# Layer products in strips of 32 columns, three VectorE operations moved to ScalarE and GpSimd, and a new plan

### What is the reference?

```python
x = x + s4_block(layernorm(x))      # f, i, o = sigmoid(x W + b), s = tanh(x Ws + bs); h = f*h + i*s over time; norm(x + o*h)
x = x + ffn(layernorm(x))           # r = sigmoid(xr Wr); out = r * (relu(xk Wk)**2 @ Wv)
x = x + attention(layernorm(x))     # 16 heads of 16, causal, softmax; then Wo
x = x + ffn(layernorm(x))           # the same weights; x is 4096 tokens x 256, float32
```

### Which lines change?

The layers' products (not the transposes) are computed in four matmuls of 32 columns each in place of one of 128. For units from 4 on, ScalarE writes q and k whole to a buffer in SBUF and GpSimd subtracts the first part to make the second, which VectorE did from PSUM. For the 26 feed-forward passes that aren't at the ends, ScalarE copies kv out of PSUM, and GpSimd computes 1 + tanh and its product with kv, which VectorE did in one operation. The plan's constants are others, and it counts the layers' products as of pv's division.

```diff
+COLUMNS = 32
-MOST = {"max": 4, "scores": 5, "job": 5}
-KEPT = 1
+MOST = {"max": 4, "scores": 6, "job": 6}
+KEPT = 2
-AHEAD = 36199
-LEAD = 18.25
-NEAR = 0
-SOON, TWO = 0, -3100
+AHEAD = 8143525455
+LEAD = 1691.422
+NEAR = 3900
+SOON, TWO = 0, -5800
-WORTH = {"max": 3000, "dve": 1.6, "scores": 2950, "act": 1.953, "half": -2700, "pv": 1200, "stay": -11650,
-         "two": -5450, "ring": -8700, "last": -10200, "job": -900, "age": 0.001, "same": 2700, "after": -4350,
-         "rest": 1050}
+WORTH = {"max": 2976.2, "dve": 1.61812, "scores": 2432.1, "act": 1.50601, "half": -12750.9, "pv": -310.2,
+         "stay": -32869.7, "two": -45412.6, "ring": -39217.0, "last": -15882.7, "job": 1849.5, "age": 0.0,
+         "same": 15033.8, "after": 272.8, "rest": 1343.6}
-TOGETHER = 100
-EXPS_SINCE = 28
-DIVISION = {"shift": "pv"}
+TOGETHER = 200
+EXPS_SINCE = 30
+DIVISION = dict.fromkeys(("shift", "f", "i", "s", "o", "r", "k", "kv", "q", "kk", "v", "proj"), "pv")
...
+                elif op[0] in ("p.q1", "p.kk1"):
...
+                    nc.gpsimd.tensor_tensor(parts[:, 1], a_whole, parts[:, 0], ALU.subtract)\
+                        .then_inc(part1_ready[n], 1)
+                elif op[0] == "r.affine":
...
+                    nc.gpsimd.tensor_scalar(f_n, f_n, 1.0, 1.0, ALU.mult, ALU.add).then_inc(r_affine, 1)
+                elif op[0] == "p.rkv":
...
+                    nc.gpsimd.tensor_tensor(f_n, f_n, f_kv, ALU.mult).then_inc(rkv_ready, 1)
...
+                elif op[0] == "kv.copy":
...
+                    act.activation(f_kv, bank_tok(BANK["kv", u, f]), ACT.Copy).then_inc(kv_copied, 1)
...
+                elif op[0] in ("q.full", "kk.full"):
...
+                    for e in range(CT):
+                        ins = act.activation(a_whole[:, e], bank_chan(BANK[n, u])[:, e], ACT.Identity,
+                                             bias=cols[:, COL["aq" if n == "q" else "ak"], e:e + 1])
+                    ins.then_inc(whole_ready[n], 1)
...
             def channels_out(b, w, src, e):
                 for k in range(CT):
-                    ins = nc.tensor.matmul(bank_chan(b)[:, e], w[:, k, e * P:(e + 1) * P], src[:, k],
-                                           start=(k == 0), stop=(k == CT - 1))
+                    for c in range(0, P, COLUMNS):
+                        ins = nc.tensor.matmul(bank_chan(b)[c:c + COLUMNS, e],
+                                               w[:, k, e * P + c:e * P + c + COLUMNS], src[:, k],
+                                               start=(k == 0), stop=(k == CT - 1))
                 return ins
 
             def tokens_out(b, w, src, j):
                 for k in range(CT):
-                    ins = nc.tensor.matmul(bank_tok(b)[:, j], src[:, k, j * P:(j + 1) * P], w[:, k],
-                                           start=(k == 0), stop=(k == CT - 1))
+                    for c in range(0, P, COLUMNS):
+                        ins = nc.tensor.matmul(bank_tok(b)[c:c + COLUMNS, j],
+                                               src[:, k, j * P + c:j * P + c + COLUMNS], w[:, k],
+                                               start=(k == 0), stop=(k == CT - 1))
                 return ins
```

More of the change, by code:

```diff
@@ L74, in gates_late, with parts_late @@
 def gates_late(u):
+    return u >= EARLY
+def parts_late(u):
     return u >= EARLY
@@ L109 @@
             "s.tanh": 780, "o.tanh": 780, "r.tanh": 480, "k.relu": 480, "q.part0": 780, "kk.part0": 780,
-            "v.copy": 500, "shift.copy": 480, "oT": 490, "square": 480, "x3.copy": 480, "z.copy": 480, "act.load_k": 2800},
+            "v.copy": 500, "shift.copy": 480, "oT": 490, "square": 480, "kv.copy": 480, "q.full": 780, "kk.full": 780, "x3.copy": 480, "z.copy": 480, "act.load_k": 2800},
     "DVE": {"ln.stats": 660, "ln.mean": 140, "is": 620, "scan": 1320, "y": 700, "z": 620, "mixk": 830, "mixr": 830,
@@ L115 @@
     "POOL": {"ln.norm": 2550, "z.norm": 5100, "rstd": 1100, "f.affine": 600, "x+beta": 1290, "diff": 1250, "k2": 1050,
-             "x2": 1290, "x2+bo": 1290, "p.x3": 1290, "p.z": 1290, "mask": 650, "i.affine": 617, "p.is": 1290, "o.affine": 617, "p.y": 1400, "scale.raise": 1100, "prev": 250, "p.mixk": 2400, "p.mixr": 2400, "consts": 6800},
+             "x2": 1290, "x2+bo": 1290, "p.x3": 1290, "p.z": 1290, "r.affine": 617, "p.rkv": 1290, "p.q1": 1290, "p.kk1": 1290, "mask": 650, "i.affine": 617, "p.is": 1290, "o.affine": 617, "p.y": 1400, "scale.raise": 1100, "prev": 250, "p.mixk": 2400, "p.mixr": 2400, "consts": 6800},
     "SP": {"load_x": 500, "store_x2": 500, "store_q": 1000, "store_k": 1000, "load_k": 2800, "load_q": 2800,
@@ L125 @@
           ("prepare",): 21000, ("halve.v",): 21000}
[L126 to L129, removed]
+READER = {"x1T.copy": "x1T", "f.tanh": "f", "i.tanh": "i", "s.tanh": "s", "o.tanh": "o", "z": "yT", "z.copy":
+          "yT", "ffnT.copy": "ffnT", "r.tanh": "r", "k.relu": "k", "r*kv": "kv", "kv.copy": "kv", "x3T.copy":
+          "x3T", "q.part1": "q", "q.full": "q", "kk.full": "kk", "kk.part1": "kk", "v.copy": "v", "aT.copy":
+          "aT", "x3": "proj", "x3.copy": "proj", "shift.copy": "shift", "norm": "out", "scale.bound": "bound",
+          "bo.add": "bo"}
 def followed():
@@ L206, in followed @@
         op(("ln.stats", u, LN_A), x2(u, FIRST), normalized(u - 1, LN_A))
-        normalize(u, LN_A, ("x3T", u - 1))
+        normalize(u, LN_A, ("x3T", u - 1), *([("p.kk1", u - 1)] if parts_late(u - 1) else []))
         op(("x3T", u), normalized(u, LN_A), ("v", u - 1, 1))
@@ L213, in followed @@
             op((n + ".part0", u), (n, u, 1))
-            op((n + ".part1", u), (n + ".part0", u))
-            op((parts, u), (n + ".part1", u))
+            if parts_late(u):
+                op((n + ".full", u), (n + ".part0", u), *([("p.q1", u)] if n == "kk" else []))
+                op(("p." + n + "1", u), (n + ".full", u))
+                op((parts, u), ("p." + n + "1", u))
+            else:
+                op((n + ".part1", u), (n + ".part0", u))
+                op((parts, u), (n + ".part1", u))
         op(("v", u, 0), ("x3T.copy", u))
@@ L256, in followed @@
             op(("kv", u, f, 1), ("kv", u, f, 0))
-            op(("r*kv", u, f), ("kv", u, f, 1), ("r.tanh", u, f), *so_on("r*kv", u - 1, f))
-            op(x2(u, f), ("r*kv", u, f))
+            if at_ends(u, f):
+                op(("r*kv", u, f), ("kv", u, f, 1), ("r.tanh", u, f), *so_on("r*kv", u - 1, f))
+                op(x2(u, f), ("r*kv", u, f))
+            else:
+                op(("r.affine", u, f), ("r.tanh", u, f))
+                op(("kv.copy", u, f), ("kv", u, f, 1), ("r", u, f, 1))
+                op(("p.rkv", u, f), ("kv.copy", u, f), ("r.affine", u, f))
+                op(x2(u, f), ("p.rkv", u, f))
     for s, (g, c) in enumerate(STEPS):
@@ L654, in build @@
         f_n, f_xr, f_xk = tok(5), chan(6), chan(7)
+        f_kv = tok(6)
         a_n3, a_x3T = tok(8), chan(9)
+        a_whole = chan(8)
         a_qp, a_kp = (rows_[:, n * ROW:(n + 1) * ROW].bitcast(F16).rearrange("p (r k t) -> p r k t", r=2, k=CT)
@@ L728, in build @@
         x3_copied = sem("x3_copied")
+        r_affine, kv_copied = sem("r_affine"), sem("kv_copied")
         f_affine, is_ready, h_ready, y_ready, z_ready = (sem(n) for n in ("f_affine", "is_ready", "h_ready",
@@ L738, in build @@
         part1_ready = {n: sem(n + "_part1_ready") for n in ("q", "kk")}
+        whole_ready = {n: sem(n + "_whole_ready") for n in ("q", "kk")}
         q_stored, k_stored = sem("q_stored"), sem("k_stored")
@@ L767, in build @@
                 LAYER[op[1:]] = len(LAYER)
+        COPIED = {}
+        for u, f in LAYER:
+            if not at_ends(u, f):
+                COPIED[u, f] = len(COPIED) + 1
         def nth(u, ln):
@@ L957, in _ @@
                             pool.wait_ge(full["x3T"], u)
+                        if parts_late(u - 1):
+                            pool.wait_ge(part1_ready["kk"], u)
                         normalize(a_n3, a_stream[u % STREAMS], ln).then_inc(n3_ready, 1)
@@ L1061, in _ @@
                     nc.gpsimd.tensor_tensor(c_stream, c_stream, c_proj, ALU.add).then_inc(x3_ready, 1)
+                elif op[0] in ("p.q1", "p.kk1"):
+                    n, u = op[0][2:-1], op[1]
+                    parts = a_qp if n == "q" else a_kp
+                    pool.wait_ge(whole_ready[n], u - EARLY + 1)
+                    pool.wait_ge(part0_ready[n], u + 1)
+                    nc.gpsimd.tensor_tensor(parts[:, 1], a_whole, parts[:, 0], ALU.subtract)\
+                        .then_inc(part1_ready[n], 1)
+                elif op[0] == "r.affine":
+                    _, u, f = op
+                    pool.wait_ge(t_ready, LAYER[u, f] + 1)
+                    nc.gpsimd.tensor_scalar(f_n, f_n, 1.0, 1.0, ALU.mult, ALU.add).then_inc(r_affine, 1)
+                elif op[0] == "p.rkv":
+                    _, u, f = op
+                    pool.wait_ge(r_affine, COPIED[u, f])
+                    pool.wait_ge(kv_copied, COPIED[u, f])
```

(22 more changed lines are left out.)

### Where does the old version spend its time?

The page is one execution under the profiler, slowest core; times in us unless marked ns, Lnnn a source line. Parts: engine busy times, 40 slices in busy tenths (PEclk is TensorE's granted clock), DMA queues, the critical chain, the costliest instruction groups (busy, mean ns, idle before and its releaser), DMA issues.

```text
span 1783.9 us, 34777 instructions
## 1 busy us (share of the span) xinstructions
PE 1742.3 (98%) x12872; PEld 761.8 (43%) x12872; DVE 1533.4 (86%) x3040; ACT 1312.9 (74%) x2660; POOL 615.0 (34%) x927
## 2 busy tenths in 40 slices
PE   8999999999999999999999999999999999999998
PEld 8766655533445433443433443433232333323214
DVE  6685994799999999999999998999999999999802
ACT  3345465588685678778688777688979788887894
POOL 4257868714337432333501524402010222120001
PEclk9999999999999999999999999999999999999999
DMA  4232121200002000020000002100002000000000
GB/s 110 59 65 53 34 49 39 53 11 18 24 12 53 29 12 6 19 47 6 23 6 13 7 24 29 29 6 1 1 25 28 17 12 7 13 2 8 1 1 12
DMA packets 56956, 43.01 MB, mean 24 GB/s; under 512 B 8788, under 2 KB 56788, under 8 KB 56788
## 3 DMA queue, kind: packets, MB, share of 16 engines
q1 hardware_dynamic: 54548, 39.75, 9.4%
q10 hardware_dynamic: 2240, 1.05, 0.4%
HBM read 24.00 MB, written 16.25 MB: 23 GB/s over the span
## 4 chain that ended last, share of the span: by engine, by line
PE 69%; DVE 19%; ACT 6%; issue 3%; POOL 2%; DMA 0%; ACTq 0%; SPq 0%; DVEq 0%; POOLq 0%
PE psum L1690 20%; DVE span_max L1433 14%; PE psum L1637 12%; PE psum L1669 12%; PE psum L1490 11%; PE psum L1496 10%; ACT probs L1188 3%; PE psum L1484 2%; ACT probs L1199 2%; PE psum L1699 1%; PE psum L1644 1%; DVE rows L1372 1%; DVE small L1290 1%; PE psum L1652 0%; POOL small L924 0%
## 5 line engine op out<-in xcount | busy, mean ns | idle before, releaser
L1433 DVE TENSOR_REDUCE span_max<-psum 128x1 f32<-128x512 f32 (+3 forms) x2304 | 1317.5, 639 | 84.0 <-PE psum L1637 57.7
L1188 ACT ACTIVATE probs<-psum 128x512 f32<-128x512 f32 (+3 forms) x2054 | 994.4, 572 | 144.2 <-PE psum L1669 138.2
L1690 PE MATMUL psum<-probs,v_aug 128*17 128x512 f32 (+3 forms) x4608 | 566.0, 563 | 1.9 <-POOL probs L1068 1.0
L1637 PE MATMUL psum<-k_stack,q_stack 48*128 48x512 f16 (+3 forms) x2304 | 515.7, 363 | 6.9 <-DVE span_max L1433 4.2
L1669 PE MATMUL psum<-q_stack,k_stack 50*128 50x512 f16 (+3 forms) x2304 | 516.9, 365 | 5.5 <-ACT probs L1199 1.2
L1669 PEld LDWEIGHTS psum<-q_stack,k_stack 50*128 50x128 f16 x2304 | 141.4, 93 | 436.5 <-ACT probs L1188 278.9
L1637 PEld LDWEIGHTS psum<-k_stack,q_stack 48*128 48x128 f16 x2304 | 160.1, 94 | 249.3 <-DVE span_max L1433 169.6
L1068 POOL TENSOR_SCALAR_AFFINE_SELECT probs<-probs 128x512 f32<-128x512 f32 x128 | 81.5, 642 | 429.8 <-ACT probs L1188 287.9
L1690 PEld LDWEIGHTS psum<-probs,v_aug 128*17 128x17 f32 x4608 | 76.6, 95 | 140.0 <-issue 119.1
L1199 ACT ACTIVATE probs<-psum 128x1024 f32<-128x1024 f32 (+3 forms) x125 | 116.4, 969 | 19.5 <-PE psum L1669 19.1
L1107 ACT ACTIVATE rows<-psum,cols 128x256 f32<-128x256 f32 x128 | 53.6, 470 | 91.3 <-PE psum L1490 90.9
(11 more groups left out here) (134 smaller groups left out, 1575.3 us busy)
## 6 DMA issues: line engine op xcount, KB each, us to landing
q_stack<-q_parts SPq DMA_DIRECT2D x192, 32.0 KB, 2.0
k_stack<-k_parts SPq DMA_DIRECT2D x42, 128.0 KB, 4.8
rows<-in_x SPq DMA_DIRECT2D x16, 256.0 KB, 2.8
q_parts<-rows SPq DMA_DIRECT2D x32, 128.0 KB, 1.9
k_parts<-rows SPq DMA_DIRECT2D x32, 128.0 KB, 2.0
out<-rows SPq DMA_DIRECT2D x16, 256.0 KB, 2.1
x_rows<-rows SPq DMA_DIRECT2D x14, 256.0 KB, 2.2
rows<-x_rows SPq DMA_DIRECT2D x14, 256.0 KB, 2.7
```

The lines of the kernel that those rows point to most:

```text
L1188: act.activation(probs[:, tile % PROBS, i, q0:], bank(b)[:, q0:], ACT.Exp, scale=SCALE / QK_SCALE).then_inc(exp_done, 1)
L1433: nc.vector.tensor_reduce(span_max[:, s % SPAN_RING, row:row + 1, k0 // SPAN:k0 // SPAN + 1], bank(b)[:, 0:k1 - k0], AX.X, ALU.max).then_i ...
L1637: ins = nc.tensor.matmul(bank(b)[:, 0:k1 - k0], q_stack[row:row + SCORE_ROWS, s % Q_RING, u, qt * P:(qt + 1) * P], k_stack[row:row + SCORE ...
L1690: ins = nc.tensor.matmul(pv_bank[32 * h:32 * h + VW, q0:], v_aug[:, j, g * HG + h, :], probs[:, tile % PROBS, h, q0:], start=(j == 0), sto ...
```

### What were the times without the change?

| | value |
|---|---|
| median time | 1784.84 us (1783.78 to 1785.69) |
| profiled execution | 1785.71 us, span 1783.9 us |
| TensorE (PE) busy | 1742.3 us, 98%, 12872 matmul records |
| VectorE (DVE) busy | 1533.4 us, 86% |
| ScalarE (ACT) busy | 1312.9 us, 74% |
| GpSimd (POOL) busy | 615.0 us, 34% |
| chain that ended last | PE 69%, DVE 19%, ACT 6%, issue 3%, POOL 2% |
| mean granted TensorE clock | 0.997 of full |

### Did it help?

Run time went down by 1.2%.

| | time | ratio to before, 95% interval |
|---|---|---|
| before | 1785.26 us | |
| after | 1764.72 us (1762.16 to 1766.43) | 0.9884 (0.9869 to 0.9900) |

The account below looks back on a forecast made before the run. The prediction took TensorE, 98% busy, to bound the kernel: 31 us from strips plus 15 beside probs times v, less some 10 at transposes, about 36 us. 1785 less 36, nothing for the plan, gave 1749 us, range 1718 to 1784.

Parts of the forecast that it names:

- TensorE sets the time, at 98% busy, and VectorE, at 86%, is the second limit: Whole kernel: TensorE, busy 98% of the span, bounds the time; VectorE at 86% comes second and won't stop TensorE's gain.
- A product in strips costs 0.07 us less: Layer products on TensorE: four records cut in strips cost like probs times v, 0.99 us in place of 1.06.
- The feared 1.12 us: Layer products: four times the instructions hold TensorE up, 1.12 us per product, 1812 us in all; chance of slower 0.13.
- All 448 products save 0.07 us each, 31 us: Layer products on TensorE: 1792 records in fours make 448 products, each 0.07 us cheaper, 31 us together.
- 15 us from places beside probs times v: TensorE: a third of the products stand beside probs times v, each saving one more change, about 0.1 us; 15 us.
- 10 us lost at transposes: TensorE: strip products beside transposes lose about 0.1 us each, taking some 10 us back.
- the first term: Layer products on TensorE: 448 products times 0.07 us saved, 31 us.
- The sum over the strips, 36 us: TensorE's time: 31 us from products, 15 beside probs times v, some 10 lost at transposes; about 36 us saved.
- VectorE loses 40 us: VectorE: r times kv, 17.7 us, and the second parts of twelve units, 22.8 us, go; 40 us in all.
- no separate saving comes of it: VectorE's relief: no saving expected from it beyond a few us of fewer waits.
- Nothing added for the plan: Order of the whole kernel: the new plan reshuffles everything, with a longer chain for r times kv; nothing added.

### Why was the prediction right in sign and half off in its reasons?

The main cause of the 20.5 us is VectorE's relief under an order made for it. With the changed kernel's TensorE order kept to the instruction and VectorE doing r times kv and the second parts of q and k again, the kernel took 1780.87 us: about 15 us of the gain gone. The 32-column products are worth about 6 us (1770.56 us with them undone), and the order without relief nothing that can be measured: strips in the old order took 1782.02 us, strips in the new order without the relief 1780.87. Shown is the worth of moving the three operations. That it works through VectorE's reductions of the maxima is read from the waits of those two runs with the same TensorE order: without the relief TensorE waited 268 us for banks that VectorE had yet to reduce, with it 250.

- *TensorE sets the time, at 98% busy, and VectorE, at 86%, is the second limit.* That is a reading of the busy shares, and they mislead. 98% says that hardly any idle time is recorded, not that TensorE streams; the waits for banks that VectorE and ScalarE have yet to read lie between the overlapping matmuls of scores and maxima. The chain of before already gave VectorE 19%, 14% for the reductions, and the time of the scores and maxima on 64-row halves, added up from the start of each piece to the start of the next, was 680.3 us with VectorE relieved and 696.2 us without, in one order.
- *A product in strips costs 0.07 us less.* Right where it stands alone between scores and maxima, which use the array in 64-row halves: 1.063 us before and 1.003 after, 0.06. The feared 1.12 us, from four times as many instructions, didn't come.
- *All 448 products save 0.07 us each, 31 us.* This step failed. Only the products that stand alone between two halves have that price, 117 of 448 in the kernel before. In a row of products there was no change of the array's division to save (0.863 us each from start to start, both ways); the first of a row behind halves wins 0.08 (0.968 to 0.888), the last before halves loses 0.02 (0.959 to 0.979), one before a transpose loses 0.115 (0.863 to 0.978). With the strips alone, in the old order, the products went from 442.4 to 433.2 us, and the kernel from 1786.68 to 1782.02.
- *15 us from places beside probs times v, 10 us lost at transposes.* The first is too large: a third of the products was to stand there, 149, and in the changed plan some 50 pieces of probs times v have a product behind them. A piece of probs times v gains 0.11 us by that and most of these products 0.08, an estimate of 9 us, of which 2.4 are in the first term already. Nor does the plan change less often between the whole array, halves and strips: 1730 times, and 1692 before. The loss at transposes was of the right kind: a transpose between two products went from 0.437 to 0.586 us, and all transposes together took 5 us more. The sum over the strips, 36 us, measured 4 to 6.
- *VectorE loses 40 us, and no separate saving comes of it.* The 40 us of operations were right (48 and 26 of them gone; the busy time, in which records that overlap count once, fell by 26 us). Their worth was put at nothing beyond a few us, and is about 15: this step failed too. ScalarE took on about as much and had room in this order, 76% busy.
- *Nothing added for the plan.* Right for the order alone, and wrong for its tie to the offload: the same three operations moved within the old order made the kernel 24 us slower (1810.28 us), with longer waits for GpSimd's results (VectorE's statistics 38.6 us, and 23.2 before).

So the forecast of 1749 us overshot because of the strips, and the 15 us from VectorE that it left out hid part of that. That 20.5 us came of the 36 is luck: by the mechanism that the forecast added up, 4 to 6 would have come. By the Trainium skill (TensorEngine Tiling (Array Packing), Key Properties) changing the tiling mode drains TensorE, and a move between tiles of one mode doesn't. The traces agree: product to product costs 0.863 us in both kernels, and a product behind halves 0.888 to 0.968. Their number alone doesn't give the price, however: with the strips alone it rose from 1692 to 1759, and the kernel took 4.7 us less, as a change from halves to strips and back costs 0.06 us less than one to whole products and back.

Some things stay open. The 15 us are measured with VectorE's operations at the places of ScalarE's copies; a plan made for that list might have lost less. How they divide between r times kv and the second parts wasn't measured, nor which of the two did the harm in the old order. And where the plan was made anew, once for the changed kernel with VectorE's old work (1845.12 us) and once for the old kernel with the relief alone (1894.79 us), it isn't known which constant spoils it.

### What carries over to other kernels?

Price a change of division by its borders, not by its pieces: count how many pieces have a border on each side, also those that get a new one. Where TensorE is 98% busy with overlapping matmuls, look at the share of the other engines in the chain of waits before calling their relief worthless. And when a kernel's order comes from a planner, keep the order fixed to the instruction to test who does a piece of work: planned anew, the same test was 3 to 6% off for reasons of its own.

### What did the runs show of the hardware?

- Sixteen matmul records of 32 columns with sixteen weight loads take as long as four of 128 columns when they follow their like: 0.863 us either way, so the number of instructions cost nothing here.
- The borders are not alike. From halves to whole products and back was 1.063 us, from halves to strips and back 1.003 us, over a stream of 0.863: 0.20 and 0.14 us. From strips to a whole-array transpose and back to strips adds 0.15 us to the transpose (0.437 to 0.586) and 0.115 to the product before it.
- GpSimd's product of two 128x512 float32 tiles took 1.27 us, where VectorE's single operation, reading PSUM, took 0.68, and VectorE's difference of two such tiles in SBUF 0.68 as well. By the Trainium skill (GPSIMD Engine Reference, Engine selection) two-input elementwise work is about twice as slow on GpSimd; the trace agrees, with 1.27 against 0.68 us.
